# Attention value products in two halves of the queries, one in every step, with a later normalisation and other PSUM units for small transposes

## What was changed

The value products of a group are issued in six parts, three tiles of keys times two ranges of the queries (0 to 127 and 128 to 257), one in each of six following steps. The normalisation `norm` goes from 9.95 to 12.15 in the timetable. The steps `mT` (transposes of maxima) and `lat` (the key and value latents) take their PSUM units from the ring of three large ones.

```diff
+PVS = 2 * NC
+HALF = 128
-    "mT": 12.05, "LAG": 18.0, "pv0": 4.2, "pv1": 6.2, "pv2": 7.7, "norm": 9.95,
+    "mT": 12.05, "LAG": 18.0, "pv": 4.2, "norm": 12.15,
...
-            for t in range(NC):
-                yield at + AT[f"pv{t}"], ("pv", i, g, t)
+            for k in range(PVS):
+                yield at + AT["pv"] + k, ("pv", i, g, k)
...
-SMALL = {"lat", "mT", "pv", "gate", "cwT"}
+SMALL = {"pv", "gate", "cwT"}
...
-                _, i, g, t = step
-                b = i // 2
+                _, i, g, k = step
+                b, t = i // 2, k // 2
+                cols = slice(0, HALF) if k % 2 == 0 else slice(HALF, TP)
                 pe.wait_ge(a_free, A_NO["p2", i, 6 * g + 2 * t + 1] + 1)
-                u = unit(step) if t == 0 else unit_of(step)
+                u = unit(step) if k == 0 else unit_of(step)
                 kn = TC - (t == NC - 1)
                 for j in range(4):
-                    ins = pe.matmul(u[32 * j:32 * j + 32, 0, 0:TP], Vt[b % 2][0:kn, t, 8 * (i % 2) + 4 * g + j, :],
-                                    P[0:kn, g, 4 * t + j, :], start=t == 0, stop=t == NC - 1,
+                    ins = pe.matmul(u[32 * j:32 * j + 32, 0, cols], Vt[b % 2][0:kn, t, 8 * (i % 2) + 4 * g + j, :],
+                                    P[0:kn, g, 4 * t + j, cols], start=k == 0, stop=k == PVS - 1,
                                     tile_position=(0, 32 * j))
-                if t == NC - 1:
+                if k == PVS - 1:
                     ins.then_inc(v_full, 1)
```

More of the change, by code:

```diff
@@ L177 @@
 A_STEPS = {"q", "k", "v", "p2", "xf", "r", "q1", "k1", "qe", "ke", "kT", "xx", "gl"}
-LAST = {s for s in walk() if s[0] != "pv" or s[3] == NC - 1}
+LAST = {s for s in walk() if s[0] != "pv" or s[3] == PVS - 1}
 V_NO = {s: n for n, s in enumerate(s for s in walk() if s[0] in V_STEPS and s in LAST)}
 A_NO = {s: n for n, s in enumerate(s for s in walk() if s[0] in A_STEPS)}
-SMALL = {"lat", "mT", "pv", "gate", "cwT"}
+SMALL = {"pv", "gate", "cwT"}
 RINGS = ([s for s in walk() if s[0] in V_STEPS | A_STEPS and s[0] not in SMALL],
@@ L935, in _ @@
                 if b >= 2:
-                    act.wait_ge(v_full, V_NO["pv", 2 * b - 3, 1, NC - 1] + 1)
+                    act.wait_ge(v_full, V_NO["pv", 2 * b - 3, 1, PVS - 1] + 1)
                 for t in range(NC):
@@ L953, in _ @@
                 if i and n % 6 == 0:
-                    act.wait_ge(v_full, V_NO["pv", i - 1, g, NC - 1] + 1)
+                    act.wait_ge(v_full, V_NO["pv", i - 1, g, PVS - 1] + 1)
                 k = 2 * n - 12 * g
@@ L976, in _ @@
                 else:
-                    act.wait_ge(v_full, V_NO["pv", 5, 1, NC - 1] + 1)
+                    act.wait_ge(v_full, V_NO["pv", 5, 1, PVS - 1] + 1)
                 act.activation(er[:, :, :].rearrange("p t d -> p (t d)"), flat(u)[0:TC, 0:NC * D],
```

## The program it belongs to

```python
scores = jnp.einsum('bhqd,bhkd->bhqk', q, k) / np.float32(np.sqrt(HD))
attn = jax.nn.softmax(scores, axis=-1)
out = jnp.einsum('bhqk,bhkd->bhqd', attn, v)
out = out.transpose(0, 2, 1, 3).reshape(b, s, NH * HD)
return out @ wo.T
```

## Where the time went without the edit

| | before |
|---|---|
| median of 3 runs | 585.12 us |
| the profiled execution's own time | 584.17 us |
| its span | 582.4 us |
| mean granted TensorE clock | 0.799 |
| TensorE busy | 463.4 us (80%) |
| VectorE busy | 329.4 us (57%) |
| ScalarE busy | 231.0 us (40%) |
| GpSimd busy | 126.4 us (22%) |
| L661, value products, busy | 47.1 us, 384 records of mean 579 ns |

### Its profile

The page is one execution under the profiler, slowest core; times in us unless marked ns, Lnnn a source line. Parts: engine busy times, 40 slices in busy tenths (PEclk is TensorE's granted clock), DMA queues, the critical chain, the costliest instruction groups (busy, mean ns, idle before and its releaser), DMA issues.

```text
span 582.4 us, 8524 instructions
## 1 busy us (share of the span) xinstructions
PE 463.4 (80%) x3252; PEld 371.2 (64%) x3252; DVE 329.4 (57%) x666; ACT 231.0 (40%) x453; POOL 126.4 (22%) x216
## 2 busy tenths in 40 slices
PE   4377478879789789775779988453899999999996
PEld 2255254347236235553769977342799999999995
DVE  1633745644753665646532746756697556656664
ACT  1322135455445566474377485422341211121111
POOL 3531502113213331312231144302461000000000
PEclk9877555558656656877869999775899999999999
DMA  8344603113211110000010011011130000000000
GB/s 228 88 104 116 167 16 75 56 55 75 56 52 40 49 55 2 2 0 1 1 55 1 2 54 56 0 56 54 53 112 1 19 2 0 19 1 2 20 1 19
DMA packets 12617, 25.70 MB, mean 44 GB/s; under 512 B 2096, under 2 KB 8784, under 8 KB 12576
## 3 DMA queue, kind: packets, MB, share of 16 engines
q1 hardware_dynamic: 12576, 25.15, 15.3%
HBM read 19.73 MB, written 5.28 MB: 43 GB/s over the span
## 4 chain that ended last, share of the span: by engine, by line
PE 63%; DVE 22%; ACT 7%; issue 4%; POOL 2%; DMA 1%; DVEq 0%; SPq 0%; ACTq 0%; POOLq 0%
PE unit L538 15%; PE unit L539 14%; PE unit L540 14%; PE unit L661 6%; PE unit L634 3%; DVE mx L1205 3%; PE unit L592 3%; DVE st L1127 3%; ACT xn L872 2%; PE unit L651 2%; PE unit L565 2%; DVE ehh L1135 1%; DVE X L1236 1%; DVE ehl L1136 1%; DVE xm L1248 1%
## 5 line engine op out<-in xcount | busy, mean ns | idle before, releaser
L1205 DVE TENSOR_REDUCE mx<-unit 86x2 f32<-86x514 f32 x96 | 63.4, 687 | 35.2 <-PE unit L634 34.4
L1028 ACT ACTIVATE es<-unit,cst 128x258 f32<-128x258 f32 x72 | 30.3, 473 | 123.1 <-PE unit L540 123.1
L538 PE MATMUL unit<-XMh,We 128*128 128x258 f32 x256 | 72.5, 283 | 0.2 <-ACT es L1028 0.2
L539 PE MATMUL unit<-XMl,We 128*128 128x258 f32 x256 | 72.2, 282 | 0.0
L540 PE MATMUL unit<-XMh,We 128*128 128x258 f32 x256 | 72.1, 282 | 0.0
L956 ACT ACTIVATE P<-unit 86x516 f32<-86x516 f32 x96 | 54.9, 587 | 26.6 <-PE unit L651 26.2
L634 PE MATMUL unit<-Kst,Qst 48*86 48x258 f32 x192 | 43.8, 463 | 14.9 <-DVE mx L1205 5.3
L1364 DVE SCALAR_TENSOR_TENSOR eg<-unit,cst,es 128x258 f32<-128x258 f32 x64 | 28.1, 481 | 46.8 <-PE unit L540 46.4
L661 PE MATMUL unit<-P,Vt 86*32 86x258 f32 (+1 forms) x384 | 47.1, 579 | 7.1 <-DVE of L1227 5.4
L634 PEld LDWEIGHTS unit<-Kst,Qst 48*86 48x86 f32 x192 | 20.1, 212 | 50.7 <-ACT P L956 24.1
L651 PE MATMUL unit<-Qst,Kst 50*86 50x258 f32 x192 | 40.1, 419 | 13.7 <-DVE mx L1205 8.7
(11 more groups left out here) (231 smaller groups left out, 1171.5 us busy)
## 6 DMA issues: line engine op xcount, KB each, us to landing
stage<-experts SPq DMA_DIRECT2D x9, 768.0 KB, 4.2
qk_scratch<-qh SPq DMA_DIRECT2D x16, 129.0 KB, 2.5
qk_scratch<-ql SPq DMA_DIRECT2D x16, 129.0 KB, 2.5
Qst<-qk_scratch SPq DMA_DIRECT2D x16, 129.0 KB, 2.6
Kst<-qk_scratch SPq DMA_DIRECT2D x16, 129.0 KB, 2.6
stage<-weights SPq DMA_DIRECT2D x3, 512.0 KB, 3.6
xps<-patches SPq DMA_DIRECT2D x4, 338.6 KB, 10.8
Qst<-qk_scratch SPq DMA_DIRECT2D x16, 64.5 KB, 2.6
```

The source lines that it names most:

```text
L538: pe.matmul(dst, lh, rh, start=first, stop=False)
L539: pe.matmul(dst, lh, rl, start=False, stop=False)
L1028: ins = act.activation(es[:, n % 2, m], UP_A[:, m, 0:TP], ACT.Silu, bias=cst[:, a:a + 1])
L1205: dve.tensor_reduce(mx[:, i % 2, n // 4, n % 4::4], u[0:TC, :, 0:T], AX, ALU.max).then_inc(v_free, 1)
```

## On the chip

Slower: a run takes 3.5% more time than it did.

| | before | after |
|---|---|---|
| median | 584.97 us (4 runs, 584.50 to 586.67) | 606.58 us (4 runs, 601.65 to 609.07) |
| profiled execution's own time | 584.17 us | 609.07 us |
| its span | 582.4 us | 607.3 us |
| mean granted TensorE clock | 0.799 | 0.774 |
| TensorE busy | 463.4 us (80%) | 486.7 us (80%) |

The ratio after to before is 1.0354, with a 95% interval of 1.0281 to 1.0426: 21.6 us slower.

A forecast was written before the change was run, and what follows sets the result against it. Where the clock is granted at 0.5, TensorE was taken to set the attention's pace. The sum 585.1 - 5.4 - 3 + 6.7 + 1 = 584.4 us became 584.0 us predicted, 8 times in 10 between 573 and 594.

The forecast's parts named there:

- the gain of shorter waits: First layer's softmax attention: 5.4 us of waits for normalisation removed, and perhaps 3 us of those for late maxima.
- the price of half parts: Value products on TensorE at the low clock: halves repeat 0.14 us of non-streaming time, 48 bursts, 6.7 us more.
- Normalising two steps later still leaves the output product its operands.: First layer's attention: the later normalisation was claimed to come early enough for the output product; no cost entered.
- first value product's wait for the normalisation: Every second group's first value product waits for a shared small unit; moving the transposes removes 5.4 us in seven waits.
- 3 us taken for late maxima: Bursts hold back score products, so maxima come late, 8.7 us in 16 waits; smaller bursts take perhaps 3 us off.
- 1 us for transposes in large units: Transposes of maxima cost the large ring one unit eight times, some tenths each, 1 us more in all.
- steadier work: TensorE's clock in the attention: steadier work may keep it up a little longer, so 584 us was put as likeliest.
- strongest way to slower: 32-column weight loads, 16 for 8, stop hiding: 0.3 us per burst, 8 us more, 592 us; slower overall had 0.40.

## Afterwards

### Why the prediction was wrong

The prediction said 584.0 us, between 573 and 594, with the gain of shorter waits and the price of half parts about even. The kernel took 606.58 us, 3.5% more.

**The main cause: the later normalisation stands behind other work in VectorE's order, and output products wait for it.** This is the step that failed: "Normalising two steps later still leaves the output product its operands." The prediction gives no working for it and puts its cost at nothing. In the timetable 1.75 steps are indeed left between the normalisation and the output product; what it left out is what stands between them on the in-order engines. In the changed kernel TensorE waits 8.8 us for the low part of the heads, in four waits, where it did not wait before. The longest, 5.0 us, is that of the last image: the normalisation now stands behind the square of the third image's keys, for which VectorE sits idle 6.12 us. Moving the normalisation of the sixteenth and last group of heads alone back brought the time from 606.6 to 593.6 us; moving it alone to the late place in the kernel before made that one slower by 10.5 us (595.2 us). Moving the three other groups that an output product follows earlier as well brought it to 585.7 us, within 0.4% of the kernel before, with all half parts, the new PSUM rings and twelve late normalisations kept.

**A local wait cost more than its length.** The last output product's wait is 5.0 us, and its removal gave 13.0 us. Behind the wait TensorE restarted at 0.41 us for a record instead of 0.28 and lost 2.2 us more. The third output product restarted in the same way behind a wait of 2.2 us. Waits and slower output products together are some 15 us of the 15.6 us lost up to the last of them. The rest lies in stages whose instructions the change does not touch. From the output product to the experts the waits are the same, but TensorE was busy 90.9 us with the same products (300.6 to 428.6 us) in place of 86.6 (285.0 to 408.5 us); in the last 25.6 us before the experts its granted clock was 0.57 against 0.63 before. The whole stretch from the last output product to the experts is 4.5 us longer in the changed kernel, and 1.9 us longer with the sixteenth group back. In the expert stage, 4.8 us come from a phase: weights and hidden layer met so that two GpSimd subtractions in a row stretched VectorE's two instructions from 0.43 and 0.69 us to 3.74 and 3.96. Splitting these weights one expert later took the changed kernel to 600.7 us. That this meeting was brought on by the shifted start was not shown. With the sixteenth group's normalisation put between the square of the third image's keys and the low part of that square, the one profiled execution, its slowest (605.4 of 596.5 to 605.4 us), has the meeting too; whether the faster ones lack it is not known.

**The price of half parts was right in size on TensorE, but the time does not show it.** The prediction took 6.7 us, 0.14 us for each of 48 extra bursts. The trace shows 0.16 us at the low clock. It is paid for a burst that other work interrupts and not for a matmul: both halves in one step take 1.02 us, as the whole one did. Two kernels that differ only in half or whole products, both with the new rings and all normalisations but the sixteenth late, have ratios of 1.0113 and 1.0101 to the kernel before, 0.7 us apart.

**Half parts need the later normalisation, which the prediction did not say.** With half parts in every step the last value product ends only 0.75 of a step ahead of the old place of the normalisation. With all normalisations left there the kernel took 620.5 us with the new rings and 616.9 us with the old ones: VectorE waited 32.0 us for the first half of the reciprocal, in place of 7.8.

**The gain of the removed waits was not there either.** The prediction took 5.4 us for the first value product's wait for the normalisation. With only the small transposes and the latents moved to the large units these waits are gone, and the time is 588.6 us against 586.2 for the kernel before on that chip, not lower. With whole products and the normalisation late only where no output product follows it is 586.3 us, a ratio of 1.0002. Of the 3 us taken for late maxima, the trace shows 1.8 (8.7 us of waits before, 6.9 after). The 1 us for transposes in large units was not measured by itself. So the terms of the sum added up to about nothing, and with the four normalisations well placed so does the time; but neither the gain nor the price appears in a time by itself, so that the near-zero sum is luck as much as working.

**The clock did not rise.** The prediction hoped that steadier work would keep it up a little. The mean granted clock fell from 0.799 to 0.774, and from 105 to 120 us it was 0.50 before and after.

**The strongest way to slower that it named was not the one.** It was 32-column weight loads that no longer hide, with 0.3 us more for each burst, to 592 us. They hide: the trace has 0.16 us, and twice the loads in the old steps cost nothing (585.4 us, ratio 1.001).

### What to carry to other kernels

Before a step is put later in an order that every engine walks, read what now stands ahead of it on each engine, above all the steps that wait for another engine. Two steps' distance means nothing if one of them is a 6 us wait. A step whose result a large product follows is to be placed by that product, and the same kind of step elsewhere may be placed by the pace; here four of sixteen normalisations decided 21 us. A wait that a trace shows on the busiest engine is worth its length only if nothing else then takes its place. On the other hand, a wait of TensorE can cost more than its idle time: here 5.0 us of it were followed by a restart at the low clock, worth 2.2 us more.

### What the runs showed of the hardware that was not expected

- A burst of value products in four column groups, set between other matmuls, has a fixed cost of 0.16 us at the low clock and 0.14 us at the high one, and at the low clock the number of matmuls in it adds nothing to that. Sixteen records of 128 or 130 columns took 1.02 us, as eight of 258 did, while two bursts of eight took 1.18 us. At the high clock the figures are 0.58 us for eight whole ones and 0.72 us for two bursts.
- VectorE's cast of 128x516 from SBUF to SBUF takes 0.43 us alone and up to 3.74 us beside a GpSimd subtraction of 3.5 us; the subtraction of two such operands takes 0.69 us alone and up to 3.96. VectorE's product of a PSUM operand and an SBUF one (L1374) took 0.69 us at 459.85 us of the changed kernel, although a GpSimd subtraction ran from 459.74 to 463.26, so it was not stretched. The Trainium skill, page "SBUF — State Buffer", section "SBUF: two separate sides", says that the two engines share a pair of ports, for which GpSimd competes with a VectorE instruction in a 2-port mode or with two SBUF inputs, and that the first to start holds it for its whole instruction. The trace agrees: the cast that started at 445.21 us beside a subtraction of 445.17 to 448.66 ended at 448.95.
- After 4.97 us without work TensorE's records went from 0.28 to 0.41 us (low clock, 1.2 GHz), where it had been at the high one (2.4 GHz) before. On the other hand the clock stayed at 0.50 from 105 to 120 us of the changed kernel, although TensorE was busy all 15.00 us with value and score products:

```profile
105.00:120.00 15.00, 15.00 (x143) 6.64 (x135) 10.98 (x22) 8.36 (x16) 2.50 (x4) 0.50 0.21 55
```

  (the columns are the stretch, its length, the busy time of TensorE, weight loads, VectorE, ScalarE and GpSimd with instructions, and then the clock). The same stretch before was busy 13.21 us at 0.50. So filling TensorE's idle time with these narrow products did not raise its clock. The Trainium skill, page "TensorE: Matmul & The Clock Gate", section "What's actually happening", says that activity of the array releases the throttle. By that rule this stretch would have run at 2.4 GHz; the row shows 0.50, which is 1.2 GHz, and the measurement decides. Why these products did not release it stays open.
